# A split second product, a last stage of 512 tokens, and table stores from another queue

### Which function is being tuned?

```python
# x: 6250 x 256; 106250 edges; E = 8 experts, 512 hidden units
x = x + gnn0(layernorm(x))           # attention over edges, 4 heads
x = x + ffn0(layernorm(x))           # every token to its best 2 of 8 experts
x = x + gnn1(layernorm(x))           # attention over edges, 8 heads, elu
x = x + ffn1(layernorm(x))           # 2 experts for all tokens, then a layernorm

def ffn0(x):                          # w_full: softmax over the best two
    xn = norm(x) * gamma + beta
    for e in range(8):
        h = gelu(xn @ W1[e] + b1[e])
        y += (h @ W2[e] + b2[e]) * w_full[:, e]

def ffn1(x):                          # two experts chosen by the mean of x
    for j, e in enumerate(best_two):
        h = gelu(x @ W1[e] + b1[e])
        out += top_w[j] * (h @ W2[e] + b2[e])
    return norm(out + x) * gamma + beta
```

### What was edited?

Five things change. In the experts' part the second weights are split into a high and a low part for all eight experts (placed over the accumulator, which is dead there), the GELU's output is copied and subtracted into two parts, and the second product runs in the same three passes as the first; VectorE takes the splits ahead of the evictions, the scatter lags by three tiles, and the clearing of the accumulator moves to the table part. In the table part the stores of rows and parts go from SyncE's queue to ScalarE's, and the padding store from GpSimd's to SyncE's. GpSimd gets a drain at the start of the table part. The four small vectors of the last stage are loaded during nodes1. The last stage becomes one block with groups of 512 tokens (13, the last of 106): two-unit GELUs, the routing weight folded into the copy of the hidden units and not into the second weights, the bias and beta additions on GpSimd, and three groups of inputs loaded at its start.

```diff
...
-        def store(g):
-            u = g % TRING
-            sp.wait_ge(S("row"), first_block[g + 1])
-            sp.dma_start(rows_of_group(k.rows, g), tile_of_group(tb[:, u, :, 0:D + H], g)).then_inc(S(f"stored{u}"), 16)
-            sp.wait_ge(S("parts"), g + 1)
-            sp.dma_start(rows_of_group(k.edst, g), tile_of_group(parts[:, u, :, :, :].rearrange("p b k h -> p b (k h)"), g)).then_inc(S(f"stored{u}"), 16)
-
...
             load_y(g)
+        sp.wait_ge(S("zpad"), 1)
+        sp.dma_start(k.edst[N:PADN, :], zpad[:, :]).then_inc(S("pad"), 16)
         for g in range(NGRP):
             keep(g)
-            if g:
-                store(g - 1)
...
-        store(NGRP - 1)
...
     def gpsimd(pool):
-        pool.wait_ge(S("zpad"), 1)
-        pool.dma_start(k.edst[N:PADN, :], zpad[:, :]).then_inc(S("pad"), 16)
+        nc.gpsimd.drain()
...
             if cols.start < PADN:
-                nc.scalar.copy(k.acc[0:H, KD, cols], k.zero[0:H, :].to_broadcast([H, cols.stop - cols.start])).then_inc(S("cleared"), 1)
-
+                nc.scalar.copy(k.acc[:, :, cols], k.zero[:, :].rearrange("p (h n) -> p h n", h=1).to_broadcast([P, 3, cols.stop - cols.start])).then_inc(S("cleared"), 1)
+
+        def store_rows(g):
+            u = g % TRING
+            act.wait_ge(S("row"), first_block[g + 1])
+            act.dma_start(rows_of_group(k.rows, g), tile_of_group(tb[:, u, :, 0:D + H], g)).then_inc(S(f"stored{u}"), 16)
+
+        def store_parts(g):
+            u = g % TRING
+            act.wait_ge(S("parts"), g + 1)
+            act.dma_start(rows_of_group(k.edst, g), tile_of_group(parts[:, u, :, :, :].rearrange("p b k h -> p b (k h)"), g)).then_inc(S(f"stored{u}"), 16)
+
+        rows_at = {first_block[g + 1] + 1: g for g in range(NGRP)}
         root(0)
         root(1)
         for m, (g, b) in enumerate(block_of):
+            if m in rows_at:
+                store_rows(rows_at[m])
+                if rows_at[m]:
+                    store_parts(rows_at[m] - 1)
             if b == 0 and g + 2 < NGRP:
                 root(g + 2)
             turned(m)
...
         product(len(block_of) - 1)
...
+                for dst, src in [(k.gamma[:, 0, :], k.a["L1_ffn_gamma"].to_broadcast([P, D])), (k.beta[:, 0, :], k.a["L1_ffn_beta"].to_broadcast([P, D])),
+                                 (k.wr[:, :, :], k.a["L1_ffn_Wr"].rearrange("(h p) e -> p h e", p=P)), (k.br[:, :], k.a["L1_ffn_br"])]:
+                    sp.dma_start(dst, src).then_inc(S("small"), 16)
...
     def scalar(act):
-        act.wait_ge(S("gap"), 1)
-        nc.scalar.activation(e2[:, :, :], gap[:, :, :], ACT.Exp).then_inc(S("e2"), 1)
+        act.wait_ge(k.sem("n0_w"), 32 * E)
+        act.wait_ge(k.sem("n0_turned_in"), NB)
+        for e in range(E):
+            nc.scalar.copy(k.w2p[:, e, :, 0, :], k.w2[:, e, :, :]).then_inc(S("w2_high"), 1)
+            if e == 0:
+                act.wait_ge(S("gap"), 1)
+                nc.scalar.activation(e2[:, :, :], gap[:, :, :], ACT.Exp).then_inc(S("e2"), 1)
...
+        for e in range(E):
+            dve.wait_ge(S("w2_high"), e + 1)
+            dve.sem_inc(S("pause"), 1)
+            nc.vector.tensor_tensor(k.w2p[:, e, :, 1, :], k.w2[:, e, :, :], k.w2p[:, e, :, 0, :], ALU.subtract).then_inc(S("w2_low"), 1)
...
-    hT = view(spare, E * D + 2 * SUB * D, 2, KH, ROWS_OF_TILE)
+    hT = k.at("ex_hT", AT_W2, [P, 2, KH, ROWS_OF_TILE])
+    hp = k.at("ex_hp", AT_W2 + 8 * KH * ROWS_OF_TILE, [P, 2, 2, KH, ROWS_OF_TILE], F32R)
...
             nc.gpsimd.tensor_tensor(w1p[:, q, 1, :, :], mine, w1p[:, q, 0, :, :], ALU.subtract).then_inc(S("w1p"), 1)
-            if t >= 2:
-                spread(t - 2)
-        for t in range(NT - 2, NT):
+            if t >= SPREAD_LAG:
+                spread(t - SPREAD_LAG)
...
 
         def down(t, e):
             q = t % 2
-            pe.wait_ge(S("gelu"), t + 1)
+            pe.wait_ge(S("hp"), 2 * t + 2)
             if t >= 2:
                 pe.wait_ge(S("evicted"), t - 1)
             for s in range(SUB):
                 for c in range(KH):
-                    last = nc.tensor.matmul(psY[q][:, s, :], hT[:, q, c, s * P:(s + 1) * P],
-                                            k.w2[:, bass.ds(e, 1), c, :].rearrange("p o n -> p (o n)"), start=(c == 0), stop=(c == KH - 1))
+                    for m, (v, w) in enumerate(PASSES):
+                        last = nc.tensor.matmul(psY[q][:, s, :], hp[:, q, v, c, s * P:(s + 1) * P],
+                                                k.w2p[:, bass.ds(e, 1), c, w, :].rearrange("p o d -> p (o d)"),
+                                                start=(c == 0 and m == 0), stop=(c == KH - 1 and m == 2))
             last.then_inc(S("down"), 1)
...
-            cols = slice(t * PIECE, min(PADN, (t + 1) * PIECE))
-            nc.scalar.copy(k.acc[:, 0:KD, cols], k.zero[:, :].rearrange("p (h n) -> p h n", h=1).to_broadcast([P, KD, cols.stop - cols.start])).then_inc(S("cleared"), 1)
+                if c % 2:
+                    last.then_inc(S("gelu"), 1)
+                    act.wait_ge(S("gelu"), 2 * t + 1 + c // 2)
+                    act.sem_inc(S("pause"), 1)
+                    nc.scalar.copy(hp[:, q, 0, c - 1:c + 1, :], hT[:, q, c - 1:c + 1, :]).then_inc(S("h_high"), 1)
 
         act.wait_ge(k.sem("rt_tables"), 1)
         act.wait_ge(k.sem("n0_w"), 32 * E)
         act.wait_ge(k.sem("n0_turned_in"), NB)
         act.wait_ge(k.sem("n0_y"), NB)
         k.rows_kept(act)
+        act.wait_ge(k.sem("rt_w2_low"), E)
...
+        def split_h(t):
+            q = t % 2
+            if t >= 2:
+                dve.wait_ge(S("down"), t - 1)
+            for n in range(2):
+                dve.wait_ge(S("h_high"), 2 * t + n + 1)
+                dve.sem_inc(S("pause"), 1)
+                part = slice(2 * n, 2 * n + 2)
+                nc.vector.tensor_tensor(hp[:, q, 1, part, :], hT[:, q, part, :], hp[:, q, 0, part, :], ALU.subtract).then_inc(S("hp"), 1)
+
         scale(0)
         scale(1)
         dve.wait_ge(S("b2"), 16 * E)
-        for t in range(NT):
-            if t % 4 == 0:
-                which = expert_of(ENGINE.DVE, t)
+        for t in range(NT + 1):
+            if t < NT:
+                split_h(t)
+            if t:
+                if (t - 1) % 4 == 0:
+                    which = expert_of(ENGINE.DVE, t - 1)
+                evict(t - 1, which[(t - 1) % 4])
             if t + 2 < NT:
                 scale(t + 2)
-            evict(t, which[t % 4])
 
...
+    UNITS = K * KH
+    WIDE = 4
+    TOK = WIDE * P
+    groups = row_groups(N, WIDE)
+    sizes = [[P] * full + [tail] * (tail > 0) for row, full, tail in groups]
+    NGRP = len(groups)
+    first_block = [sum(len(s) for s in sizes[:g]) for g in range(NGRP + 1)]
+    columns = [slice(groups[g][0], groups[g][0] + sum(sizes[g])) for g in range(NGRP)]
+    BANKS, YBANKS, HRING, IO = 6, 2, 2, 3
...
+            def load(g):
+                sp.dma_start(of_group(yg, g), rows_of_group(k.y3, g)).then_inc(S(f"in{g % IO}"), 16)
+                sp.dma_start(of_group(xg, g), rows_of_group(k.x3, g)).then_inc(S(f"in{g % IO}"), 16)
+
+            for g in range(IO):
+                load(g)
...
-                sp.dma_start(w1[:, j, :, :], a["L1_ffn_W1"][bass.ds(which[j], 1), :, :].rearrange("o (h p) n -> p (o h) n", p=P)).then_inc(S("w"), 16)
-                sp.dma_start(w2[:, j, :, :], a["L1_ffn_W2"][bass.ds(which[j], 1), :, :].rearrange("o (c p) n -> p (o c) n", p=P)).then_inc(S("w"), 16)
-                sp.dma_start(b1[:, j, :], a["L1_ffn_b1"][bass.ds(which[j], 1), :, :].rearrange("o p c -> p (o c)")).then_inc(S("w"), 16)
-                sp.dma_start(b2[:, j, :], a["L1_ffn_b2"][bass.ds(which[j], 1), :]).then_inc(S("w"), 16)
+                sp.dma_start(w1[:, j, :, :], a["L1_ffn_W1"][bass.ds(which[j], 1), :, :].rearrange("o (h p) n -> p (o h) n", p=P)).then_inc(S(f"w1_{j}"), 16)
+                sp.dma_start(b1[:, j, :], a["L1_ffn_b1"][bass.ds(which[j], 1), :, :].rearrange("o p c -> p (o c)")).then_inc(S("b1"), 16)
+            for j in range(K):
+                sp.dma_start(w2[:, j, :, :], a["L1_ffn_W2"][bass.ds(which[j], 1), :, :].rearrange("o (c p) n -> p (o c) n", p=P)).then_inc(S(f"w2_{j}"), 16)
+                sp.dma_start(b2[:, j, :], a["L1_ffn_b2"][bass.ds(which[j], 1), :]).then_inc(S("b2"), 16)
+            for g in range(NGRP):
+                sp.wait_ge(S("out"), g + 1)
+                sp.dma_start(rows_of_group(a["out"], g), of_group(xg, g)).then_inc(S(f"stored{g % IO}"), 16)
+                if 1 <= g < NGRP - 2:
+                    sp.wait_ge(S(f"stored{(g - 1) % IO}"), 16 * ((g - 1) // IO + 1))
+                    load(g + 2)
...
+            def up(g, n):
+                m, j, c, tok = g * UNITS + n, n // KH, n % KH, sum(sizes[g])
+                if n == 0:
+                    pe.wait_ge(S("xp"), g + 1)
+                if g == 0 and c == 0:
+                    pe.wait_ge(S("w1p"), j + 1)
+                if m >= BANKS:
```

(194 more changed lines are left out.)

207 lines of the change are left out of this document (44 added, 163 removed).

### Where does the old version spend its time?

One profiled execution on the slowest core, in us unless ns is written; L12 is line 12 of the kernel. 1 busy time (PEld: TensorE's weight loads), 2 busy tenths in 40 slices (PEclk: granted clock), 3 DMA queues, 4 the chain that ended last, 5 costly groups with the idle time before them and its releaser, 6 DMA issues. The chain is left out here.

```text
span 3499.7 us, 82466 instructions
## 1 busy us (share of the span) xinstructions
PE 2988.1 (85%) x22671; PEld 2245.4 (64%) x22671; DVE 2645.0 (76%) x8437; ACT 2311.1 (66%) x8925; POOL 2107.5 (60%) x2224
## 2 busy tenths in 40 slices
PE   6399999999999984999955599999999998855998
PEld 5266666666666563999944366666666666534998
DVE  6388888888888785444454598999999999884777
ACT  3277677676676643444423498999999999863765
POOL 3577777777777256666621777777777777261000
PEclk9699999999999855999988699999999999956999
DMA  7655555555555267222257555555555555252222
GB/s 186 138 143 135 137 142 136 136 141 136 136 137 134 56 212 212 87 79 79 79 174 220 144 151 143 149 144 142 149 143 143 141 150 135 62 166 66 66 67 66
DMA packets 534216, 460.41 MB, mean 132 GB/s; under 512 B 315116, under 2 KB 457058, under 8 KB 533789
## 3 DMA queue, kind: packets, MB, share of 16 engines
q0 software_dynamic: 90400, 250.88, 25.6%
q1 hardware_dynamic: 442429, 204.60, 22.9%
q10 hardware_dynamic: 960, 0.01, 0.0%
HBM read 378.47 MB, written 76.70 MB: 130 GB/s over the span
## 5 line engine op out<-in xcount | busy, mean ns | idle before, releaser
L904 POOL DMA_INDIRECT e1g<-rows,srcE x832 | 812.2, 976 | 264.8 <-issue 244.8
L1185 ACT ACTIVATE e1msg<-e1g,e1wt 128x32 f32<-128x32 f32 x4160 | 913.1, 306 | 83.3 <-PE ps L1198 74.0
L904 POOL DMA_INDIRECT e0g<-rows,srcE x832 | 806.6, 969 | 260.6 <-issue 250.0
L1173 DVE TENSOR_TENSOR acc<-acc,ps 128x384 f32 x1664 | 896.5, 539 | 72.9 <-PE ps L1198 58.0
L1185 ACT ACTIVATE e0msg<-e0g,e0wd 128x64 f32<-128x64 f32 x2704 | 686.9, 334 | 75.1 <-PE ps L1198 60.3
L1197 PE MATMUL ps<-e0onehot,e0msg 128*128 128x128 f32 x3328 | 623.9, 313 | 11.0 <-issue 5.0
L1197 PE MATMUL ps<-e1onehot,e1msg 128*128 128x128 f32 x3328 | 580.3, 297 | 55.6 <-DVE e1msg L1147 52.5
L1197 PEld LDWEIGHTS ps<-e1onehot,e1msg 128*128 128x128 f32 x3328 | 441.2, 193 | 158.7 <-issue 84.7
L1197 PEld LDWEIGHTS ps<-e0onehot,e0msg 128*128 128x128 f32 x3328 | 464.5, 202 | 120.6 <-issue 66.2
L1198 PE MATMUL ps<-e0onehot,e0wt 128*4 128x128 f32 x1664 | 334.4, 284 | 0.0
L1198 PE MATMUL ps<-e1onehot,e1wt 128*8 128x128 f32 x1664 | 327.8, 279 | 0.0
(11 more groups left out here) (349 smaller groups left out, 4780.3 us busy)
## 6 DMA issues: line engine op xcount, KB each, us to landing
e0relrow<-rel_rows SPq DMA_DIRECT2D x52, 512.0 KB
e1relrow<-rel_rows SPq DMA_DIRECT2D x52, 512.0 KB
ex_xs<-xs SPq DMA_DIRECT2D x56, 257.0 KB, 2.7
e0g<-rows,srcE POOLq DMA_INDIRECT x832
e0edw<-edst SPq DMA_DIRECT2D x832, 3.0 KB
e1g<-rows,srcE POOLq DMA_INDIRECT x832
e1edw<-edst SPq DMA_DIRECT2D x832, 6.0 KB
t_ya<-yab SPq DMA_DIRECT2D x24, 512.0 KB, 6.8
```

Of the source, the lines that this page charges most:

```text
L904: nc.gpsimd.indirect_dma_start(g[:, u, j, :], None, k.rows, bass.IndirectOffsetOnAxis(ap=row, axis=0),).then_inc(S(f"gathered{u}"), 16)
L1173: nc.vector.tensor_tensor(window, window, aggr[j % NSLOT], ALU.add).then_inc(S("added"), 1)
L1185: last = nc.scalar.activation(msg[:, j % NSLOT, h * DH:(h + 1) * DH], g[:, u, j, h * DH:(h + 1) * DH], ACT.Copy, scale=weight(u, j)[:, h, :])
```

### What were the times without the change?

| what | value |
|---|---|
| measured time, median of 3 runs (3495.6 to 3496.02) | 3495.79 us |
| the profiled execution's own time | 3501.5 us |
| its span | 3499.7 us |
| TensorE matmuls busy | 2988.1 us (85%) |
| VectorE busy | 2645.0 us (76%) |
| ScalarE busy | 2311.1 us (66%) |
| GpSimd busy | 2107.5 us (60%) |

### What did the forecast say?

TensorE was taken to bound the experts' and last stages, the x2 store's turn-around the table stage. From 3495.8 us, 26 (experts), 25 (last stage) and 8 (table) came off: 3436.8, predicted as 3437 us, range 3410 to 3460.

### Did it help?

Faster: a run takes 1.5% less time than it did.

The changed kernel took 3448.39 us (median of 4 runs, 3438.62 to 3449.22) against 3495.9 us of the kernel before in the same session. The ratio is 0.9853, 95% interval 0.9841 to 0.9864: about 51 us by the ratio, 47.5 us by the medians. The execution that was profiled took 3449.18 us, with a span of 3447.4 us. The forecast was 3437 us (3410 to 3460), 59 us less.

A forecast was written before the change was run, and what follows sets the result against it.

The forecast's parts named there:

- The experts: Experts' stage: splitting the second product takes about 0.5 us off each of 56 tiles, counted as -26 us.
- The added copy and subtraction: Experts' stage: this extra work falls to ScalarE and VectorE, which wait for TensorE there; on TensorE's path, 118 us lost.
- The split of the second weights: Ahead of the experts' stage: the splits move into its wait for the first rows, with no cost counted.
- The last stage: Last stage: an earlier TensorE start and fewer, wider passes of the first product, together counted as -25 us.
- The earlier start: Last stage's head: 3.8 us from loading small vectors earlier, another 13 to 17 from splitting weights on landing without block boundary.
- the term of up to 10 us for wider passes of the first product: Last stage: 1200 passes become 576 and 48; no gain if cost follows columns alone, about 10 us if partly fixed.
- The forecast's mean of 0.119 us per pass: Last stage: 2400 passes fill 286.3 us in the kernel before, 0.119 us each.
- the head and the tail: Last stage: no loss was counted around TensorE's first passes or after its last pass.
- The table part: Table stage: moved stores alone bring little; with the early drain ahead of the closing barrier, counted as -8 us.
- the drain: Table stage: GpSimd's drain comes early, ahead of the closing barrier; included in the -8 us.
- the x2 store's turn-around on SyncE: Table stage: the loop of store, landing, next loads and next store, 10.2 us per group, stays when other stores leave.

### Why the forecast of 3437 us held in its range, and where it missed

The main cause of the gain is the experts' second product. In full floats its 8 matmuls held TensorE for 3.45 us per tile; as 24 split passes they hold it for 2.88 us. TensorE hardly idles in that stage (busy for 338.8 of 340 us before, for 300.0 of 300 us after), so the 0.57 us come off nearly each of 56 tiles: the stage went from 368.8 to 338.5 us. With the experts' part changed alone the kernel took 0.9926 of the time before (0.9909 to 0.9944), 26 us less. With only the scatter delayed by one more tile, so that GpSimd waited 45.5 us in place of 102.4 us on evictions, the stage stayed at 367.8 us and the ratio at 0.9994: the passes set the pace, not the scatters.

Point by point:

- The experts were forecast at -26 us, for a tile shorter by about 0.5 us. The mechanism was right. The term was sized from busy times, 3.61 against 3.11 us, which overlap at their ends; the distances between starts give 0.57 us and 30.3 us for the stage. The added copy and subtraction ran beside TensorE, as forecast.
- The split of the second weights was counted as free, inside the wait for the first rows. The stretch up to the first rows became 2.6 us longer, in the changed kernel and with the experts' part alone. While VectorE subtracts, GpSimd's last scatters of the tokens are issued slowly, and the first rows wait for those scatters. In the changed kernel (timeline; third column on: engine, line, operation):

```profile
1382.96 0.97 POOL L1518 DMA_INDIRECT xs<-n0y,n0rows  x1 [0.30 <-issue]
1383.61 9.17 DVE L2023 TENSOR_TENSOR f0w2p<-f0w,f0w2p 128x1024 fp32r<-128x1024 f32 x8 [0.18 <-DVE share L2019]
1384.24 1.45 POOL L1518 DMA_INDIRECT xs<-n0y,n0rows  x1 [0.31 <-issue]
1385.99 1.96 POOL L1518 DMA_INDIRECT xs<-n0y,n0rows  x1 [0.30 <-issue]
1388.25 2.56 POOL L1518 DMA_INDIRECT xs<-n0y,n0rows  x1 [0.30 <-issue]
1391.12 1.96 POOL L1518 DMA_INDIRECT xs<-n0y,n0rows  x1 [0.31 <-issue]
```

  The last four issues take 1.45 to 2.56 us, all under the eight subtractions. Without them, in the kernel before, the same four take 0.97, 0.97, 1.56 and 1.55 us, together 2.9 us less; what slowed two of them there is not shown. The Trainium skill's page "SBUF — State Buffer", section "Who interferes with whom", says that a VectorE instruction with two SBUF inputs contends with a GpSimd instruction that reads SBUF. The trace is in keeping with it: each subtraction has two such inputs, and each scatter takes its row numbers (n0rows) from SBUF. The same section reports of the Trainium skill's own probe that a tensor_tensor did not stall DMA; here the issues under it were slower, and the measurement decides.
- The last stage was forecast at -25 us and gave about 14 us in the traces (an earlier start by 20 us, a span of passes shorter by 0.7 us, a tail longer by 6.2 us), and 16 us (10 to 22) when changed alone. The earlier start, put at 17 to 21 us, was right: with the vectors loaded ahead, the weights split as they land and no block boundary between, which were not tried apart, the first pass came 14.0 us after the router's product and not 30.4 us, and the product itself came 3.5 us sooner.
- The step that failed is the term of up to 10 us for wider passes of the first product. Measured between starts at full clock, that gain is 3 us. These are the passes of one group of 250 tokens and the next group's start in the kernel before (first product L2385, second L2396), and the first of four such pairs of the last group, of 106 tokens, in the changed kernel (first product L2368, second L2381):

```profile
3221.88 5.77 PE L2385 MATMUL ps<-f1xp,f1w1p 128*128 128x250 f32 x48
3227.49 5.88 PE L2396 MATMUL ps<-f1w2p,f1hp 128*125 128x256 f32 x48
3233.20 5.76 PE L2385 MATMUL ps<-f1xp,f1w1p 128*128 128x250 f32 x48
```

```profile
3410.76 1.44 PE L2368 MATMUL ps<-f1xp,f1w1p 128*128 128x106 f32 x12
3412.04 3.10 PE L2381 MATMUL ps<-f1w2p,f1hp 128*128 128x256 f32 x24
```

  A pass of 250 columns takes 0.117 us (5.61 us for 48), one of 512 columns 0.229 us (2.75 us for 12), one of 106 columns still 0.107 us (1.28 us for 12). So the first product went from 1200 passes in 140 us to 576 and 48 passes in 132 and 5 us. The fixed part of a pass is about 0.010 us by the passes of 512 and 256 columns (2.75 us for 12, 2.87 us for 24), while 10 us from having 576 passes fewer would need 0.017 us; and the last group's short passes are not cheaper in proportion to their columns. The second product, with 24 passes fewer, saves some 2 us more. The forecast's mean of 0.119 us per pass also held 1.1 us of idle time ahead of the last group's second product and the lower clock at the start (granted 0.50 up to 3206 us).
- What the passes saved was lost again in the head and the tail, which the forecast put at nothing. In the head TensorE waits 2.9 us for the bias, whose copy stands behind the first group's splits in VectorE's queue:

```profile
3161.31 0.41 DVE L2569 COPY f1bias<-ps 128x256 f32<-128x256 f32 x1
```

  The copy ends at 3161.72, and TensorE resumes at 3161.82. The granted clock falls behind that pause (windows of the changed kernel, TensorE alone: stretch, its length, busy time, granted clock, share and rate of DMA):

```profile
3152.00:3158.80 6.80, 6.80 (x30) 1.00 0.00 0
3159.00:3162.00 3.00, 0.18 (x1) 1.00 0.00 0
3162.00:3166.00 4.00, 4.00 (x11) 0.57 0.00 0
```

  It is 1.00 up to the end of the pause and 0.57 as a mean of the 4 us after it, near the lower level of 1.2 GHz for most of them; 12 passes took 4.42 us there in place of 2.75 us. With that wait moved to the product that needs the bias, and each group's inputs loaded as soon as their buffer is free, the pause was gone and the span of passes was 281.0 us, not 285.4 us. That is 5 us less than the 286.1 us of the kernel before, so even then the 10 us were not there. The whole kernel took 0.9836 of the time before (0.9819 to 0.9852). In the tail, the inputs of the last group are loaded only after the store of the group before the one before it:

```profile
3424.92 0.38 SPq L2338 DMA_DIRECT2D out<-f1xg  x1
...
3425.75 0.52 SPq L2322 DMA_DIRECT2D f1xg<-x  x1
...
3433.65 0.72 POOL L2407 TENSOR_TENSOR acc<-acc,f1bias 106x256 f32<-106x256 f32 x1 [15.19 <-DMA f1xg<-x]
...
3434.55 0.42 DVE L2488 TENSOR_TENSOR acc<-ps,acc 106x256 f32<-106x256 f32 x1 [5.10 <-POOL acc L2407]
...
3435.77 1.38 DVE L2507 TENSOR_SCALAR acc<-acc,f1mv 128x256 f32<-128x256 f32 x4 [0.15 <-DVE f1mv L2503]
```

  VectorE stands 5.1 us for them, 4 us of it after TensorE's last pass, and the finish of the 512-token group ahead stands behind that wait in its queue. Loading them a group earlier cut the tail from 17.2 to 13.2 us. That is still 2 us over the 11.0 us of before. The wider group's finish is the likely cause, not tested by itself: in that trace it runs for 4 us (3426.21 to 3430.37) between the last eviction and the last group's own finish.
- The table part was forecast at -8 us, nearly all from the drain, on the ground that the x2 store's turn-around on SyncE stays. It was the other way round. The turn-around stayed as a loop but got shorter, from 9.2 to 8.3 us as a mean of 12 turns, and the sums took 7 to 11 us less in each kernel that had the change. Which of its edits did that, the moved stores, the moved padding or the drain, was not separated. The stretch after the sums gained 0.5 to 2.2 us, or nothing (27.1 us against 25.9 us before, in the kernel with the later bias wait and the earlier loads). Changed alone the part showed only 0.9992 (0.9981 to 1.0003); in both of its traces edges 0, which it does not touch, was 5 to 7.5 us longer than before.

That the total came within 12 us is in part luck: in the changed kernel's trace the experts (28 us net) and the table (11 us, and 2 us in the stretch after it) gave more than was counted, the table by a path from which the forecast expected little, and this covered part of the 9 to 11 us that the last stage lacked. The three parts changed one at a time sum to 45 us (26, 16 and 3); the whole change gives 51 us (48 to 56) by its ratio, within the parts' intervals taken together (28 to 61).

### What carries over to other kernels?

Where TensorE never idles, price a change of precision by the distance between starts of the matmuls, not by their busy columns, and then look at whose work the split's preparation slows down. Take the cost of a pass between starts in the steady loop, at each width that the new kernel will have, and not as a mean that holds pauses. When groups get wider, count the first group, the last group and each load's place in the order of the loop anew: here they ate all that the cheaper passes saved. Time parts one at a time, and read each from its own stretch, since stages that nobody touched move by more than a small part is worth.

### What did the runs show of the hardware that was not expected?

- A tiny VectorE cast can be held until a GpSimd instruction ends. In the changed kernel:

```profile
1560.88 2.40 POOL L2102 TENSOR_TENSOR ex_w1p<-f0w,ex_w1p 128x1024 fp32r<-128x1024 f32 x1 [0.82 <-ACT ex_w1p L2165]
...
1561.70 1.60 DVE L2207 CAST ex_dest<-ex_xs 128x2 int32<-128x2 f32 x1
```

  The cast of two columns took 0.16 us before; it now takes 1.60 us and ends at 1563.30, within 0.02 us of GpSimd's end at 1563.28. Over the 56 tiles its median is 1.59 us. It lies off TensorE's path here.
- The issue time of the same indirect DMA differs between builds: 946 to 949 ns as a median in edges 0 of most kernels here, 957 and 960 ns in two traces of one of them. Over 832 gathers that is 7 to 9 us, with no change to the instruction.
- A pass of 512 columns took 229 ns back to back at full clock (2.75 us for 12), one of 256 columns 120 ns (2.87 us for 24), so some 10 ns of each do not go with the columns (2 times 119.6 less 229.2). The Trainium skill's page "TensorE: Matmul & The Clock Gate", section "Wait — 56ns, not 53.3ns?", gives 215.7 ns for 512 columns once the clock is up; the measurement is higher here, and it decides. The two passes do not give the price of a short one: 106 columns took 107 ns (1.28 us for 12), where the line through them gives 55 ns.
